# A Mamba block, a gated block and two sign projections on one core: new places for every task, step 0's first product on VectorE, the gate product in PSUM, and step 8's turned product on GpSimd

## The chip, the cores and the metric

One NeuronCore of a Trainium2 chip runs the whole program. The metric is the device time of one execution in microseconds, as the median of the runs shown. Five engines work side by side, each through its own list of instructions, and meet at semaphores: TensorE (PE; PEld is its weight load), VectorE (DVE), ScalarE (ACT), GpSimd (POOL) and SyncE (SP, which here issues the DMAs).

## The reference, cut to what matters

The input x is 2 sequences of 1024 tokens of 128 channels, all float32. Four residual steps follow each other; a layer norm without learned scale stands ahead of each.

```python
x = x + attn_a(layernorm(x))   # state-space block
x = x + layernorm(x) @ sign(W).T
x = x + attn_b(layernorm(x))   # gated linear recurrence, itself with a residual
x = x + layernorm(x) @ sign(W).T

# attn_a: 256 inner channels, 16 states n
x_in, res = split(x @ in_proj_w + in_proj_b)
xc    = silu(conv_b + sum(pad(x_in)[k:k+l] * conv_w[k] for k in range(4)))
d_raw, Bm, Cm = split(xc @ x_proj_w + x_proj_b)          # 16 each
delta = softplus(d_raw @ dt_proj_w + dt_proj_b)
h_n(t) = exp(delta * -exp(A_log)_n) * h_n(t-1) + delta * xc * Bm_n(t)
y(t)  = sum_n h_n(t) * Cm_n(t) + xc * D_skip
out   = y * silu(res) @ out_proj_w + out_proj_b

# attn_b: 256 inner channels
xn = rms_scale * x / (norm(x) / sqrt(128) + 1e-8) * split_scale
K = sigmoid(xn @ W_K);  u, g_in, g_out = split(xn @ W_ugg)
o(t) = K(t-1) * o(t-1) + u * sigmoid(g_in) * (1 - K)
out = o * sigmoid(g_out) @ W_out + x
```

## The kernel before

**Tiling.** A chunk is 512 tokens; there are four chunks (two in each sequence). The 256 inner channels are two halves of 128 partitions. A step is one state n of one chunk: 4 x 16 = 64 steps, numbered through, so steps 0, 16, 32 and 48 begin the chunks. The recurrence of a step is one scan along 512 tokens for each half, on VectorE.

**A step.** ScalarE makes the decays dA (two ACTIVATEs, L764). The input product delta * xc * B is made in one of two ways. For the state in `DIRECT` (n = 0) GpSimd multiplies u = delta * xc by a row of B that a DMA has spread over all partitions (`bxd`, L539). For the other fifteen the product is made turned: u is turned once a chunk (`uTp` on TensorE, `uT` copied out by ScalarE), so that tokens lie on partitions and B_n is one scalar for each partition; ScalarE multiplies in four ACTIVATEs (`bxT`, L754), and TensorE turns the product back into a PSUM bank `bx` (L1048), from which the scan (L1018) reads it. GpSimd multiplies the states by the spread row of C (`hC`, L559; in the last chunk VectorE does so for two steps, L1026), and TensorE sums over the states in PSUM (`yT`, L1223). `BY_POOL` names states whose turned product GpSimd makes instead of ScalarE (L549); it is empty. Rings: 4 turned products, 3 bx banks, 6 decays, 4 state buffers, 4 hC.

**Around the steps.** Stage 1 of a chunk makes its inputs: xln (normalised x), xlnT (turned), xc, proj, dt, softplus in the parts sp, exp, ln, soft, delta, and u, bT, uT. Stage 2 uses its sums: yev, yp, yg (the gate product, L916 to L922), op, x1, ffn1, x2, then the second block: rstd2, xs, base (the residual and the norm in one, four ACTIVATEs of 128x128, L721, the same form as the four of xln, L591), xsp, xsT, the gates gi, u, k, go (their tanh tgi, tk, tgo on ScalarE; w, v, n and yb on VectorE, n being the recurrence's scan), wo, x3, rstd3, ffn2, x4. Stage 1 of the first chunk and stage 2 of the last one run in two half parts.

**Order.** Every engine's list is written by one loop, `in_order` (L364): at place g it writes stage 2's tasks of that place, then stage 1's, then half a step: step s has the places 2s and 2s + 1. A task's place is 32 c + its table's number for stage 1 of chunk c, and 32 (c + 1) + its number for stage 2. An engine waits in order, so a task that isn't ready holds up what stands behind it in that engine's list. The PSUM banks of the tasks are dealt out in the order of places (`bank_plan`, L257). Before, there are three tables for each stage: one for the first chunk or the last, one for its neighbour and one for the rest. In the summation and the multiplication GpSimd and TensorE follow the scan: `hC` of step s at place 2s and 2s + 1, the summation four steps later.

## Time and profile before

| | us |
|---|---|
| median of 3 runs | 338.0 (337.57 to 338.96) |
| profiled execution | 337.83 |
| its span, first to last instruction | 336.1 |
| TensorE busy | 273.1 (81%) |
| ScalarE busy | 276.7 (82%) |
| VectorE busy | 264.6 (79%) |
| GpSimd busy | 246.6 (73%) |

The span is what the trace covers; the rest of the execution lies around it. Busy time counts compute instructions alone. A row of a timeline has its start, its length and, in brackets, the idle time of the engine just ahead of it with what ended that. Neighbouring rows can overlap by a tenth of a microsecond, so the cost of an instruction to its engine is best read from start to start.

### The profile page before, as it was taken

To read this page: it belongs to the slowest core of one execution; us is meant where nothing else is said; L and a number is where in the kernel's file an instruction comes from. 1 tells how busy PE (TensorE), PEld (TensorE's weight loads), DVE (VectorE), ACT (ScalarE), POOL (GpSimd) and SP (SyncE) were. 2 spreads that over 40 slices of the span, in tenths; PEclk is the share of its full clock that TensorE was granted. 3 is DMA by queue.
4 is the path that set the end of the run, shared out by engine and by line. 5 is a ranking of instruction groups with operands and counts; after the bars stand their busy time and mean duration, and the time that the engine had idled before them with its cause. 6 is when DMAs were issued, how large, how long until landed. Compare 5 with 4: busy or idle time off the path is not lost.

```text
span 336.1 us, 5213 instructions
## 1 busy us (share of the span) xinstructions
PE 273.1 (81%) x1640; PEld 208.7 (62%) x1640; DVE 264.6 (79%) x418; ACT 276.7 (82%) x561; POOL 246.6 (73%) x237
## 2 busy tenths in 40 slices
PE   6996799956689899468998799587677986999795
PEld 5653545745556667356665787475456875767784
DVE  2559568765985999637599999829798999997576
ACT  1269998999998999999988999999949799941260
POOL 2073776788999959994979589998795798932742
PEclk9796589997999999958999999969977999999999
DMA  7406003040303212203030303103203015000011
GB/s 221 118 5 262 26 0 125 3 157 8 127 0 125 61 66 85 82 0 125 2 125 0 126 3 136 31 10 117 88 38 125 3 33 156 0 2 0 3 32 32
DMA packets 9487, 22.32 MB, mean 66 GB/s; under 512 B 1322, under 2 KB 6420, under 8 KB 7412
## 3 DMA queue, kind: packets, MB, share of 16 engines
q1 hardware_dynamic: 9172, 21.20, 18.4%
q10 hardware_dynamic: 288, 0.79, 0.8%
q8 instruction: 13, 0.21, 0.3%
q14 instruction: 14, 0.11, 0.1%
HBM read 20.68 MB, written 1.31 MB: 65 GB/s over the span
## 4 chain that ended last, share of the span: by engine, by line
PE 27%; ACT 25%; issue 7%; DVE 5%; POOL 1%; DVEq 0%; ACTq 0%; POOLq 0%
ACT bxT L754 11%; ACT dA L764 7%; PE side L1149 5%; PE yT L1223 5%; PE bx L1048 4%; PE side L1061 3%; DVE hst L1018 2%; PE side L1092 2%; PE side L1048 2%; PE bx L1149 2%; ACT xs L716 1%; PE side L1055 1%; ACT xt L721 1%; ACT scc L667 1%; ACT sca L668 1%
## 5 line engine op out<-in xcount | busy, mean ns | idle before, releaser
L559 POOL TENSOR_TENSOR hC<-hst,crep 128x512 f32<-128x512 f32 x124 | 173.7, 1430 | 31.1 <-DVE hst L1018 21.0
L754 ACT ACTIVATE bxT<-uT,bT 128x256 f32<-128x256 f32 x240 | 101.7, 497 | 0.1
L1048 PE MATMUL bx<-ident,bxT 128*128 128x128 f32 x480 | 70.4, 290 | 31.5 <-ACT bxT L754 21.7
L1048 PEld LDWEIGHTS bx<-ident,bxT 128*128 128x128 f32 x480 | 56.9, 148 | 50.3 <-ACT bxT L754 29.5
L764 ACT ACTIVATE dA<-delta,aneg 128x512 f32<-128x512 f32 x128 | 84.7, 712 | 0.0
L1018 DVE TENSOR_TENSOR_SCAN hst<-dA,bx 128x512 f32<-128x512 f32 x60 | 69.8, 1202 | 16.5 <-ACT dA L764 8.3
L1018 DVE TENSOR_TENSOR_SCAN hst<-dA,hst,bx 128x512 f32<-128x512 f32 x60 | 72.6, 1258 | 12.2 <-ACT dA L764 6.7
L1223 PE MATMUL yT<-ident,hC 128*128 128x128 f32 x512 | 70.1, 285 | 0.0
L1223 PEld LDWEIGHTS yT<-ident,hC 128*128 128x128 f32 x512 | 62.4, 148 | 5.8 <-issue 5.6
L1092 PE MATMUL side<-xlnT,wtap 128*128 128x512 f32 (+1 forms) x64 | 29.8, 606 | 1.4 <-issue 0.9
L1149 PE MATMUL side<-xT,wkg 128*128 128x512 f32 (+1 forms) x60 | 27.0, 562 | 3.2 <-ACT tgi L697 2.2
L453 POOL TENSOR_SCALAR ve<-mv 128x4 f32<-128x4 f32 (+1 forms) x19 | 4.3, 225 | 33.1 <-DVE mv L828 32.4
L456 POOL TENSOR_TENSOR rstd<-ve,powers 128x4 f32<-128x4 f32 (+2 forms) x19 | 20.3, 1069 | 1.6
L1092 PEld LDWEIGHTS side<-xlnT,wtap 128*128 128x128 f32 x64 | 13.1, 216 | 12.4 <-issue 11.1
L825 DVE BATCH_NORM_STATS2 st<-xt 128x6 f32<-128x128 f32 x64 | 14.2, 281 | 5.6 <-DMA xt<-in_L_attn_a_x_dram 5.1
L1149 PEld LDWEIGHTS side<-xT,wkg 128*128 128x128 f32 x60 | 10.4, 197 | 8.2 <-issue 6.0
L689 ACT ACTIVATE xT<-side 128x512 f32<-128x512 f32 (+1 forms) x11 | 5.8, 526 | 9.6 <-PE side L1048 9.6
L539 POOL TENSOR_TENSOR bxd<-u,brep 128x1024 f32<-128x1024 f32 (+1 forms) x5 | 9.6, 1922 | 5.5 <-DVE u L899 5.5
L573 ACT ACT_TABLE_LOAD x9 | 11.5, 1283 | 2.0 <-PEq L1244 1.7
L492 POOL TENSOR_TENSOR delta<-scc,delta 128x1024 f32<-128x1024 f32 (+1 forms) x4 | 8.7, 2174 | 5.9 <-DVE delta L877 5.9
L1055 PE MATMUL side<-ident 128*128 128x128 f32 x76 | 11.4, 318 | 1.6 <-POOL ident L439 1.6
L1055 PEld LDWEIGHTS side<-ident 128*128 128x128 f32 x76 | 10.7, 168 | 2.1 <-POOL ident L439 1.6
(174 smaller groups left out, 395.1 us busy)
## 6 DMA issues: line engine op xcount, KB each, us to landing
crep<-bc_scr SPq DMA_DIRECT2D x16, 1024.0 KB, 4.7
xt<-in_L_attn_a_x_dram SPq DMA_DIRECT2D x4, 256.0 KB, 4.2
brep<-bc_scr SPq DMA_DIRECT2D x4, 256.0 KB, 3.3
out_dram<-xt SPq DMA_DIRECT2D x3, 256.0 KB, 6.2
crep<-in_L_attn_a_conv_w_dram ACTq DMA_DIRECT2D x1, 512.0 KB
wkg<-in_L_attn_b_W_ugg_dram SPq DMA_DIRECT2D x1, 384.0 KB, 4.0
win<-_L_attn_a_in_proj_w_dram ACTq DMA_DIRECT2D x1, 256.0 KB, 3.5
out_dram<-xt SPq DMA_DIRECT2D x2, 128.0 KB, 1.8
```

The lines of the kernel that those rows point to most:

```text
L456: nc.gpsimd.tensor_tensor(rstd[i][:, 0:n, j0:j1], ve[i][:, 0:n, j0:j1], powers[:, 0:n, j0:j1], ALU.pow).then_inc(s_rstd[norm_place(i)], 1)
L559: nc.gpsimd.tensor_tensor(hC[:, s % N_HC, h], states(s)[:, h], crep[:, q % N_CREP, s % PER_CREP, :], ALU.mult).then_inc(hc_done, 1)
L573: act.preload_act_table_set(name)
L754: last = nc.scalar.activation(bxT[:, t % N_BXT, j, :], uT[:, par, j, :], ACT.Copy, scale=bT[:, par, j, n:n + 1])
L764: nc.scalar.activation(dA[:, s % N_DA, h, :], delta[:, par, h, :], ACT.Exp, scale=aneg[:, h, n:n + 1]).then_inc(dA_done, 1)
L825: nc.vector.bn_stats(st[i][:, j, :], src[:, j, :]).then_inc(s_bst[norm_place(i)], 1)
L1018: nc.vector.tensor_tensor_scan(out=states(s)[:, h, :], data0=dA[:, s % N_DA, h, :], data1=src, initial=0.0 if first else kept(s, h), op0=A ...
L1048: last = nc.tensor.transpose(bank[:, j * 128:(j + 1) * 128], src[:, j, :], ident[:, :])
L1055: nc.tensor.transpose(bank[:, 0:128], ident[:, :], ident[:, :])
L1092: last = nc.tensor.matmul(bank[:, 0:n], wtap[:, t, h * 128:(h + 1) * 128], xlnT[:, t0 + t:t1 + t], start=(t == 0), stop=(t == KC - 1))
L1149: nc.tensor.matmul(bank[:, 0:t1 - t0], wkg[:, lo:lo + 128], xT[:, t0:t1], start=True, stop=True).then_inc(ready[h], 1)
L1223: last = nc.tensor.matmul(yT[q][:, j * DI + h * 128:j * DI + (h + 1) * 128], hC[:, r % N_HC, h, t:t + 128], ident[:, :], is_transpose=True ...
```

## The change

It does these things:

- The places: instead of three tables for each stage every part of every chunk has its own (five for each stage), and all numbers are other ones.
- `BY_POOL = (8,)`: the turned product of steps 8, 24, 40 and 56 is made by GpSimd in one TENSOR_TENSOR of 128x1024 (L549 before), issued three steps ahead, at steps 5, 21, 37 and 53, in front of that step's multiplication.
- The product of step 0 (only of the first chunk) is made by VectorE in two parts behind u; `product_made` is the wait for it.
- The gate product stays in the PSUM bank that holds the turned sums, and is multiplied half by half.
- In the last chunk VectorE makes the factor of the second block's norm (a reciprocal instead of a power of -1); in the others GpSimd does, as before.
- The vectors of weights are turned ahead of the first chunk's normalised x, with four dummy matmuls behind it, and the other dummy groups have other lengths.
- Since tasks of neighbouring chunks may now lie closer, waits for buffers of the chunk before are added; those not shown below are of the same kind (ScalarE's xln, rh, pj and xs, TensorE's res).

The places of some tasks, worked out from both tables (chunks are numbered from 0):

| task | before | after |
|---|---|---|
| xlnT of chunk 1 | 3 | -24 |
| xln of chunk 2 | 23 | -22 |
| w0, w1 of chunk 1 | 94, 94 | 98, 103 |
| tgi0, tk0 of chunk 1 | 95, 100 | 98, 94 |
| v0, n0 of chunk 1 | 96, 96 | 99, 101 |
| uT0 of chunk 3 | 98 | 95 |
| base of chunk 1, of chunk 2 | 90, 126 | 109, 176 |

The diff, cut to its core; of the new tables those of chunks 1 to 3 (stage 1) and 1 to 2 (stage 2) are shown.

```diff
 DIRECT = (0,)
-BY_POOL = ()
+BY_POOL = (8,)
...
-S1_FIRST = dict(
...
-S1_EARLY = dict(
...
-S1 = dict(
...
-S2 = dict(
...
-S2_LATE = dict(
...
-S2_DRAIN = dict(
...
+S1 = (
...
+    dict(stats=-89, xlnp=-85, xln=-83, xc0=-80, rstd=-56, xlnT=-56, res0=-46, xb=-31, xc1=-29, res1=-28,
+         xh0=-28, rh0=-27, xc=-27, proj=-25, xh1=-25, rh1=-24, sres=-24, pj=-23, dt0=-22, dt1=-22, bTp=-21,
+         c1=-20, exp=-20, soft=-20, sp0=-20, sp1=-20, bT=-17, delta=-11, ln=-10, uTp0=-9, uTp1=-2, uT0=1,
+         uT1=1),
+    dict(xln=-86, xb=-60, xlnp=-53, res0=-32, xlnT=-32, xc0=-31, rh0=-29, xc1=-27, xh0=-23, res1=-22, xh1=-22,
+         xc=-21, rstd=-20, proj=-18, rh1=-18, pj=-16, sres=-16, dt0=-14, dt1=-14, bTp=-13, soft=-13, c1=-12,
+         exp=-12, sp0=-12, sp1=-12, bT=-11, ln=-11, delta=-9, uTp0=-5, uT0=-1, uTp1=-1, uT1=0, stats=6),
+    dict(xln=-49, xlnp=-47, xlnT=-44, res0=-42, rh0=-38, xc0=-33, xc1=-28, xc=-27, xh0=-27, res1=-25, xh1=-25,
+         proj=-22, rh1=-21, pj=-19, bTp=-18, bT=-15, sres=-15, stats=-15, dt1=-14, dt0=-12, soft=-10, c1=-9,
+         exp=-9, ln=-9, sp0=-9, sp1=-9, delta=-5, uTp0=-3, uTp1=-3, uT0=-1, uT1=1, xb=3, rstd=8),
+)
+S2 = (
...
+    dict(yg=10, yp=10, yev=11, op=12, x1=14, rstd1=15, x1p=15, rstd2=17, x2=17, ffn1=18, x1T=18, gi1=29, k0=29,
+         xsp=29, tgi1=30, tk0=30, xs=30, xsT=30, gi0=32, go1=33, go0=34, k1=34, tgi0=34, u0=34, w0=34, v0=35,
+         tgo1=36, u1=36, n0=37, tk1=39, v1=39, w1=39, yb0=39, n1=41, tgo0=41, yb1=42, wo=44, x3=44, base=45,
+         x3p=45, rstd3=46, ffn2=48, x3T=52, x4=53),
+    dict(yg=8, yp=9, op=10, x1=10, yev=10, rstd1=12, x1p=14, rstd2=18, ffn1=20, x2=20, x1T=25, xsp=26, gi0=29,
+         w1=29, xs=29, gi1=30, u1=30, w0=31, xsT=31, k0=33, u0=33, v0=33, v1=33, k1=34, n0=34, tgi0=35, tgi1=35,
+         go0=37, n1=38, tgo0=38, tk0=38, tk1=38, go1=40, wo=52, yb0=54, yb1=58, tgo1=60, x3p=70, x3=76, base=80,
+         rstd3=102, x3T=102, x4=140, ffn2=147),
...
+)
...
-    at = S1 if c >= 2 else S1_EARLY if c else S1_FIRST
-    return {name: 2 * NS * c + at[name] + (SKEW if j0 else 0) for name in at}
+    return {name: 2 * NS * c + at for name, at in S1[p].items()}
...
-    at = S2 if c < NCH - 2 else S2_LATE if c < NCH - 1 else S2_DRAIN
-    return {name: 2 * NS * (c + 1) + at[name] + (SKEW if j0 else 0) for name in at}
+    return {name: 2 * NS * (c + 1) + at for name, at in S2[p].items()}
...
-WARM = dict(xlnp=24, proj=6, op=6, xsp=30, wo=16)
+WARM = dict(xlnp=24, xc=4, proj=2, op=0, xsp=34, wo=8)
...
+        def product_made(engine, k):
+
+            if k == 0:
+                engine.wait_ge(s_bxfirst, len(FIRST_PARTS))
+            else:
+                engine.wait_ge(bxd_done, k)
...
                 if "rstd1" in now:
+                    if c:
+                        pool.wait_ge(s_x2, c)
                     inverse_std(NORM1, p, j0, j1)
                 if "rstd2" in now:
+                    if c:
+                        pool.wait_ge(s_xs, TJ * c)
+                        pool.wait_ge(s_base, c)
                     inverse_std(NORM2, p, j0, j1)
...
-                    rms_scale(p, j0, j1)
                     if c < NCH - 1:
+                        rms_scale(p, j0, j1)
...
-                if half == 0 and 0 <= a < STEPS and direct(a):
+                if half == 0 and 0 < a < STEPS and direct(a):
                     ca, k = a // NS, direct_before(a)
                     pool.wait_ge(brep_in[k % N_BREP], 16 * (k // N_BREP + 1))
                     if k >= N_BXD:
                         pool.wait_ge(scan_done, 2 * direct_step(k - N_BXD) + 2)
 
-                    for t0, t1 in FIRST_PARTS if a == 0 else [(0, CT)]:
-                        pool.wait_ge(s_u, s1_through(ca) - (t1 < CT))
-                        last = nc.gpsimd.tensor_tensor(bxd[:, k % N_BXD, :, t0:t1], u[:, :, t0:t1],
-                                                       brep[:, k % N_BREP, t0:t1].unsqueeze(1).broadcast_to([128, H, t1 - t0]),
-                                                       ALU.mult)
-                    last.then_inc(bxd_done, 1)
+                    pool.wait_ge(s_u, s1_through(ca))
+                    nc.gpsimd.tensor_tensor(bxd[:, k % N_BXD], u[:, :, :],
+                                            brep[:, k % N_BREP, :].unsqueeze(1).broadcast_to([128, H, CT]),
+                                            ALU.mult).then_inc(bxd_done, 1)
...
-                gate("gi", tgi, s_gip, s_tgi)
-                if "tk0" in now and c:
+                if ("tgi0" in now or "tgi1" in now) and c:
                     act.wait_ge(s_kc, c)
-                gate("k", kb[:, :, 1:1 + CT], s_kp, s_tk)
+                gate("gi", tgi, s_gip, s_tgi, s_yb)
+                gate("k", kb[:, :, 1:1 + CT], s_kp, s_tk, (s_kc, s_kc))
...
+                    if c == 0:
+                        dve.wait_ge(s_u, p + 1)
+                        dve.wait_ge(brep_in[0], 16)
+                        nc.vector.tensor_tensor(bxd[:, 0, :, t0:t1], u[:, :, t0:t1],
+                                                brep[:, 0, t0:t1].unsqueeze(1).broadcast_to([128, H, n]),
+                                                ALU.mult).then_inc(s_bxfirst, 1)
...
                 if "yg" in now:
+                    if c:
+                        dve.wait_ge(s_opp, c)
                     for h in range(H):
                         dve.wait_ge(s_yp, 2 * p + h + 1)
-                        nc.vector.scalar_tensor_tensor(out=yg[:, h, t0:t1], in0=xc[:, c % N_XC, h, t0:t1],
-                                                       scalar=vec[:, R_DSK + h:R_DSK + h + 1], in1=plan["2", p, f"yp{h}"][:, 0:n],
+                        y = plan["2", p, f"yp{h}"][:, 0:n]
+                        nc.vector.scalar_tensor_tensor(out=y, in0=xc[:, c % N_XC, h, t0:t1],
+                                                       scalar=vec[:, R_DSK + h:R_DSK + h + 1], in1=y,
                                                        op0=ALU.mult, op1=ALU.add).then_inc(s_yd, 1)
-                    dve.wait_ge(s_yd, 2 * (p + 1))
                     dve.wait_ge(s_sres, s1_through(c))
-                    nc.vector.tensor_tensor(yg[:, :, t0:t1], yg[:, :, t0:t1], sres[:, par, :, t0:t1],
-                                            ALU.mult).then_inc(s_yg, 1)
+                    for h in range(H):
+                        dve.wait_ge(s_yd, 2 * p + h + 1)
+                        nc.vector.tensor_tensor(yg[:, h, t0:t1], plan["2", p, f"yp{h}"][:, 0:n], sres[:, par, h, t0:t1],
+                                                ALU.mult).then_inc(s_yg, 1)
...
                 if "xs" in now and c == NCH - 1:
+                    dve.wait_ge(s_rstd[2], p + 1)
+                    dve.wait_ge(s_xsp, c)
+                    nc.vector.tensor_tensor(nrm[:, j0:j1], rstd[NORM2][:, 1, j0:j1], rstd[NORM2][:, 0, j0:j1],
+                                            ALU.mult).then_inc(s_nrm, 1)
+                    dve.wait_ge(s_nrm, p + 1)
+                    nc.vector.tensor_scalar(nrme[:, j0:j1], nrm[:, j0:j1], RMS_EPS, None, ALU.add).then_inc(s_nrme, 1)
+                    dve.wait_ge(s_nrme, p + 1)
+                    nc.vector.reciprocal(nrm[:, j0:j1], nrme[:, j0:j1]).then_inc(s_inrm, 1)
+                    dve.wait_ge(s_inrm, p + 1)
+                    nc.vector.tensor_tensor(sxs[:, j0:j1], nrm[:, j0:j1], rstd[NORM2][:, 0, j0:j1], ALU.mult).then_inc(s_sxs, 1)
...
+                        vbank = claim(bx[0], (s_vec, 1))
+                        pe.wait_ge(ld_vec, N_LD_VEC)
+                        nc.tensor.transpose(vbank[:, 0:R_END], vrows[:, :], ident[0:R_END, 0:R_END]).then_inc(s_vps, 1)
                     normalised(pe, p)
                     turn(bank, xln[:, j0:j1, :], s_xlnp)
-                    if c == 0 and t1 == CT:
-                        bank = claim(bx[0], (s_vec, 1))
-                        pe.wait_ge(ld_vec, N_LD_VEC)
-                        nc.tensor.transpose(bank[:, 0:R_END], vrows[:, :], ident[0:R_END, 0:R_END]).then_inc(s_vps, 1)
+                    if p == 0:
+                        keep_warm(bx[1], WARM["xc"])
```

## Rows read from the trace of the kernel before

**Rows 1.** Busy time by stretch: start:end, length, then each engine's busy us (instructions).

```profile
core 0: us, PE busy (x) PEld busy (x) DVE busy (x) ACT busy (x) POOL busy (x), PEclk, DMA share, GB/s
34.54:94.00 59.46, 45.89 (x264) 33.14 (x263) 43.32 (x38) 58.24 (x118) 48.48 (x34) 0.89 0.17 60
94.00:160.86 66.86, 54.83 (x320) 39.75 (x318) 51.78 (x62) 65.21 (x130) 56.52 (x49) 0.92 0.19 68
160.86:231.86 71.00, 61.78 (x376) 46.22 (x376) 59.76 (x84) 67.40 (x134) 61.24 (x51) 0.95 0.19 65
231.86:241.69 9.83, 8.06 (x56) 6.29 (x56) 7.13 (x8) 9.55 (x20) 8.82 (x7) 1.00 0.01 3
241.69:299.20 57.51, 46.29 (x322) 38.94 (x323) 55.88 (x80) 47.73 (x101) 45.96 (x43) 0.94 0.20 65
```

**Rows 2.** ScalarE's timeline, us: start, length, line, what; base to decay, then around step 48.

```profile
218.05 1.63 ACT L721 ACTIVATE xt<-xt,base_off,base_scale 128x128 f32<-128x128 f32 x4
219.59 1.69 ACT L754 ACTIVATE bxT<-uT,bT 128x256 f32<-128x256 f32 x4
221.18 1.32 ACT L764 ACTIVATE dA<-delta,aneg 128x512 f32<-128x512 f32 x2
...
231.38 0.58 ACT L697 ACTIVATE tgi<-side 128x512 f32<-128x512 f32 x1
231.86 1.32 ACT L764 ACTIVATE dA<-delta,aneg 128x512 f32<-128x512 f32 x2
233.09 0.60 ACT L680 ACTIVATE uT<-side 128x512 f32<-128x512 f32 x1
...
237.41 0.60 ACT L697 ACTIVATE kb<-side 128x512 f32<-128x512 f32 x1
238.04 0.63 ACT L733 ACTIVATE kb<-kb 128x512 f32<-128x512 f32 x1
```

**Rows 3.** VectorE's timeline: the first scan, around step 48, and the last multiplication.

```profile
38.07 2.34 DVE L1018 TENSOR_TENSOR_SCAN hst<-dA,bxd 128x512 f32<-128x512 f32 x2 [3.81 <-POOL bxd L539]
...
232.46 1.25 DVE L950 SCALAR_TENSOR_TENSOR tgi<-tgi,side 128x512 f32<-128x512 f32 x2
234.40 2.33 DVE L1018 TENSOR_TENSOR_SCAN hst<-dA,bx 128x512 f32<-128x512 f32 x2 [0.69 <-PE bx L1048]
238.71 0.85 DVE L959 SCALAR_TENSOR_TENSOR tgi<-kb,tgi 128x512 f32<-128x512 f32 x1 [1.97 <-ACT kb L733]
239.59 2.17 DVE L968 TENSOR_TENSOR_SCAN tgi<-kb,scar,tgi 128x512 f32<-128x512 f32 x1
241.69 2.43 DVE L1018 TENSOR_TENSOR_SCAN hst<-dA,hst,bxd 128x512 f32<-128x512 f32 x2
...
248.06 1.25 DVE L968 TENSOR_TENSOR_SCAN tgi<-kb,scar,tgi 128x512 f32<-128x512 f32 x1
...
298.00 1.22 DVE L1026 TENSOR_TENSOR hC<-hst,crep 128x1024 f32<-128x1024 f32 x1
```

**Rows 4.** Groups by form: shapes xcount, then busy us, mean ns, idle before.

```profile
L559 POOL TENSOR_TENSOR hC<-hst,crep 128x512 f32<-128x512 f32 x124 | 173.7, 1430 | 31.1 <-DVE hst L1018 21.0 <-PE yT L1223 9.4
L539 POOL TENSOR_TENSOR bxd<-u,brep 128x1024 f32<-128x1024 f32 x3 | 7.1, 2361 | 5.5 <-DVE u L899 5.5
...
L539 POOL TENSOR_TENSOR bxd<-u,brep 128x512 f32<-128x512 f32 x2 | 2.5, 1264 | 0.0
...
L899 DVE TENSOR_TENSOR u<-delta,xc 128x512 f32<-128x512 f32 x2 | 1.4, 692 | 0.1
```

**Rows 5.** GpSimd's timeline: its multiplications of steps 21 and 53.

```profile
119.71 3.59 POOL L559 TENSOR_TENSOR hC<-hst,crep 128x512 f32<-128x512 f32 x2 [2.35 <-DVE hst L1018]
...
265.10 1.28 POOL L559 TENSOR_TENSOR hC<-hst,crep 128x512 f32<-128x512 f32 x1 [2.35 <-DVE hst L1018]
```

**Rows 6.** ScalarE's timeline: its longest wait behind the lead-in.

```profile
250.31 0.60 ACT L697 ACTIVATE tgo<-side 128x512 f32<-128x512 f32 x1 [4.85 <-PE side L1149]
```

**Rows 7.** VectorE's waits: engine line <- what ended them, us in total, times, longest.

```profile
DVE xs L944 <- POOL sxs L469: 3.3, 2, 2.9
```

More of the change, by code:

```diff
@@ L734, in stage2 @@
                                              bias=0.5).then_inc(s_k[h], 1)
[L735 to L737 removed]
+                gate("go", tgo, s_gop, s_tgo, (s_wop, s_wop))
                 if "x3T" in now:
```

73 lines of the change are left out of this document (41 added, 32 removed).

## The prediction

> **What bounds the kernel now.** I read the table of stretches first [rows 1], because the share of busy time over the whole span mixes three situations. From the first decay instruction to 231.86 us (where the decay of step 48, the first of the last chunk, starts) ScalarE is busy 58.24 + 65.21 + 67.40 = 190.85 of 197.32 us: it sets the pace, and VectorE, GpSimd and TensorE each have more idle time there. From 241.69 (the first scan of step 48) to 299.20 it is the other way round: VectorE is busy 55.88 of 57.51 us and ScalarE only 47.73. Between them lie 9.83 us in which nothing is full: step 48's decay is there, but its scan waits. After 299.20 no engine is full; that is the drain, a chain through all engines.
>
> Then the timelines. ScalarE's shows what a step costs it and what is strung between steps [rows 2]; VectorE's shows why the scan of step 48 is late [rows 3]: the scans of step 47 start at 234.40, and behind them stand v0 and the scan n0 of the stage before (238.71 and 239.59), v0 after 1.97 us of waiting for ScalarE's k gate; only then comes 241.69.
>
> I work from the profiled execution: 336.1 us of span and 1.73 us around it, 337.83 us, which is 0.17 us under the median of the runs, 338.0.
>
> **Step 1: ScalarE's stretch.** A product of a step is four ACTIVATEs that cost it 221.18 - 219.59 = 1.59 us from start to start [rows 2]. Four go; those of steps 8, 24 and 40 lie in this stretch: 3 x 1.59 = 4.77 us. The new places move more: chunk 2's xln from place 23 to -22, in front of step 0, and chunk 1's base from 90 to 109, behind step 48; each is four ACTIVATEs of one form, 219.59 - 218.05 = 1.54 us. Chunk 1's tgi0 goes behind step 48 (place 95 to 98), 231.86 - 231.38 = 0.48 us; its tk0 comes in front of it (100 to 94), with its scaling 0.60 + 0.63 = 1.23 us. Chunk 1's xlnT leaves (3 to -24) and chunk 3's uT0 comes in (98 to 95), two copies of one form, about 0.60 us each. Sum: -4.77 - 1.54 - 1.54 - 0.48 + 1.23 = -7.10 us. Step 48's decay would start at 231.86 - 7.10 = 224.76 if ScalarE's idle time stayed 6.47 us.
>
> It will not stay. Its idle was 1.22, 1.65 and 3.60 us in the three chunks [rows 1], growing as the other engines filled; a shorter stretch with the same work on them resembles the third chunk throughout: 3 x 3.60 = 10.8, 4.3 more. I take +4: 228.8. Bounds: 0, and +8, which is the longest wait of ScalarE that the trace has, 4.85 us [rows 6], not quite twice.
>
> **Step 2: GpSimd's product.** It is one TENSOR_TENSOR 128x1024 of two operands, one of them broadcast. The nearest row is the step 0 product, 2361 ns, and no row of two operands of this size is shorter; the other end is two multiplications of 128x512 at the mean 1430 ns, 2.86 us [rows 4]. I take 2.36. GpSimd's sum in the first stretch is 48.48 + 56.52 + 61.24 = 166.24 us. It gains 3 x 2.36, loses the first step 0 product (two of 1264 ns, 2.53 us) and comes to 170.8 of about 194 us, 88%, still under ScalarE's 184.
>
> The product is issued at step 5 of each chunk in front of that step's multiplication; behind it in the queue stand both multiplications, then TensorE's summation and, through the ring of four states, the scan of step 9. In chunks 1 to 3 GpSimd idled just there, 2.35 us ahead of step 21's multiplication and 2.35 ahead of step 53's (two of three such rows; step 37's is like them), waiting for the scan [rows 5]. The product needs nothing of that scan, so it fills this idle time. I cost it at nothing on the path; with that cover gone it costs 2.36 us of GpSimd's queue a chunk. Its own waits, for uT and for a free turned buffer (step 4 summed into its banks), are over by then, since step 4's scan has run.
>
> The other waits that the change adds are for buffers of the chunk before. The tightest is GpSimd's rstd2 of chunk 2 (place 114) on chunk 1's base at ScalarE (109); behind it stand step 57's multiplications. ScalarE issues base some five places, two and a half steps, earlier, so I cost these at nothing; if it is late, one base, 1.54 us, of GpSimd's queue. The loads of B and C rows stay on SyncE, and start with pj, which moves to an earlier place in chunks 1 to 3 (for chunk 1 from 13 to 9).
>
> VectorE's two-input instructions do feel GpSimd: scan n0 took 2.17 us at 239.59, while its like at 248.06 took 1.25 [rows 3]. So a difference of 0.92 us lies in my rows already, and GpSimd's present instructions are mostly the shorter multiplication. Beside this row stands the Trainium skill, SBUF — State Buffer, section Who interferes with whom: a VectorE instruction with two SBUF inputs and a GpSimd instruction reading SBUF exclude each other, and the later one is blocked for the whole of the other. By that rule a 2.36 us product can block for 2.36; by the row it would be 0.92. The rule speaks against the change and is a rival below.
>
> **Step 3: the lead-in.** VectorE's first scan waited 3.81 us for GpSimd's step 0 product [rows 3]; now VectorE makes it as two instructions of the form of u, 692 ns each [rows 4]. That wait goes, but what is late next is ScalarE, which starts its stretch when delta is made and not when the product is. Meanwhile 1.54 + 0.60 us of moved work stand in front of step 0. I take 0; bounds -3.81 (ScalarE too gets the whole wait) and +2.14 (none of the moved work is covered).
>
> **Step 4: from step 48 to the last multiplication.** v0 and n0 now stand behind step 48's scans (96 to 99 and 101), and the two w as well (94 to 98 and 103). So the 9.83 us go: the scan follows its decay pair (1.32 us) or step 47's scans. I take 2.0 us after the decay starts, 230.8; bounds 1.3, and 9.83 if something else holds it. VectorE's load behind that grows by what moved in: 1.25 (the pair w) + 0.85 (v0) + 2.17 (n0) = 4.27 us [rows 3]. The stretch was 298.00 + 1.22 - 241.69 = 57.53 us; now 61.8. ScalarE isn't in the way: 47.73 busy before, less one product and base of chunk 2 (moved to place 176), plus base of chunk 1. The last multiplication ends at 230.8 + 61.8 = 292.6 instead of 299.22: -6.6 us.
>
> **Step 5: the drain.** The product in PSUM replaces one 128x1024 instruction by two of 128x512: even, and it falls together with the rest of the gate. The last chunk's normalisation factor moves from GpSimd to VectorE, which waited 3.3 us in two waits for it [rows 7]; but GpSimd's own first instructions for it remain, and chunk 2's base (1.54 us) and the second half's inverse deviation behind the first half's base come into this part. I take -1.0; bounds -3.3 and +3 (about twice that base).
>
> **Sum:** 337.83 - 6.6 - 1.0 = 330.2 us; with 0.17 for the median, 330.4.
>
> **Rivals.**
> (a) The scan of step 48 stays held as now, by another wait (u, TensorE's turns, the step 0 product): 228.8 + 9.83 + 61.8 = 300.4, +1.2; with the drain and the median's 0.17, 338.2, no change. For it: at place 93 TensorE now turns xs and makes gi1 and k0 in front of step 46's summation. Against: the three instructions that fill the hold are moved behind it.
>
> (b) GpSimd becomes the bound: it keeps its 197.32 - 166.24 = 31.1 us of idle and has 170.8 of work, so the first stretch takes 201.9 us; step 48 starts at 236.4, the scan at 238.4, the last multiplication ends at 300.2; 338.0. For it: its idle time is waiting in a ring with the scans and not slack. Against: ScalarE was busy 98% in the first chunk with GpSimd at 82%.
>
> (c) A VectorE instruction of two inputs waits for the whole product: in the last chunk the product (place 106) meets n1 and yb1 (105 and 106), and VectorE is the path there: +2.36 us, 332.8. In the first stretch VectorE has 197.32 - 154.86 = 42.5 us of idle to take it. For it: n0 lengthened by 0.92. Against: the product may start after n1. This is what the page's rule of step 2 would do here.
>
> (d) The slower side: the new places put TensorE's and VectorE's instructions one or two places ahead of the ScalarE instruction that they wait for (gi in front of xsT, v0 in front of tk0, yb0 in front of tgo0). If that lets the ring run dry, ScalarE waits as it did at 250.31, 4.85 us [rows 6], once more in each of chunks 1 and 2, and the hold ahead of step 48 stays: 224.76 + 9.7 + 9.83 + 61.8 = 306.1, +6.9; in all 343.9. It decides once more than 11.7 us are lost, which is what steps 1, 4 and 5 give with no added idle (224.76 + 2.0 + 61.8 = 288.6, 10.7 before 299.22, and the drain's 1.0); here 17.5 are. For it: the one place where the trace has such a loop cost that much. Against: all idle time of ScalarE up to step 48 is 6.47 us now.
>
> **How the numbers follow.** My forecast 0.62, (a) 0.09, (b) 0.08, (c) 0.08, (d) 0.13. No change means within 0.5%, about 1.7 us, what a measurement of this kernel can tell. Faster: the forecast without 0.03 for its upper end, (c), and half of (a) and (b), which land a little lower: 0.62 - 0.03 + 0.08 + 0.08 = 0.75; same: the other half and that end, 0.11; slower: (d) and 0.01 of what is left, 0.14. The forecast's own range is 324 to 335: 3 us of idle, 3 of the scan's start and 2 of the drain either way, not all at once. The range to hold 8 in 10 takes in (a) to (c): 323 to 338.5; (d) and the lucky ends stay out.
>
> **What would show it.** ScalarE: 224 ACTIVATEs in the group of bxT where there were 240; its first stretch near 194 us. GpSimd: a group bxT of four at 2.3 to 2.5 us, each just ahead of a step 5 multiplication, with less idle behind. VectorE: first scan some 2.5 us earlier, the scan of step 48 within 3 us of its decay, 60 to 63 us from there to the last multiplication. Wrong would be: step 48's decay later than 234, a hold behind it of over 5 us, GpSimd products over 3 us, or a drain over 37 us.

## The result, and the profile after

The changed kernel takes 329.6 us in the median of four runs (327.86 to 333.58) beside 338.5 us for the kernel before (337.57 to 340.6); the ratio is 0.971 (95% interval 0.964 to 0.978). Run again beside the experiments it took 331.0 us (328.6 to 333.73) and the kernel before 340.1 us, ratio 0.972 (0.965 to 0.979). The profile read here is of this second time, an execution of 332.31 us with a span of 330.6 us and a mean clock of 0.928, because the first profiled execution (333.58 us, span 331.8, mean granted clock 0.913) was a slow one; it is used beside runs whose clock in the lead-in was as low.

The lead-in is the time up to the first decay, ScalarE's stretch the time from there to the decay of step 48, and the hold the time from that decay to step 48's scan.

Busy time by stretch after, cut at the first decay, at steps 16, 32 and 48, and at the last multiplication (columns as in [rows 1]):

```profile
core 0: us, PE busy (x) PEld busy (x) DVE busy (x) ACT busy (x) POOL busy (x), PEclk, DMA share, GB/s
0.00:37.73 37.73, 32.91 (x117) 21.64 (x118) 21.09 (x71) 19.95 (x43) 11.88 (x28) 0.82 0.46 141
37.73:94.00 56.27, 41.74 (x247) 33.07 (x246) 44.21 (x37) 55.05 (x110) 45.94 (x32) 0.88 0.17 63
94.00:166.50 72.50, 62.23 (x362) 45.02 (x361) 61.23 (x69) 68.71 (x136) 66.75 (x54) 0.93 0.18 63
166.50:231.00 64.50, 55.29 (x364) 43.08 (x363) 57.69 (x81) 60.59 (x118) 58.91 (x49) 0.95 0.20 71
231.00:294.22 63.22, 52.18 (x357) 42.05 (x356) 61.73 (x85) 53.09 (x112) 57.26 (x50) 0.97 0.18 59
294.22:330.60 36.38, 28.69 (x190) 23.56 (x188) 28.65 (x94) 12.56 (x33) 10.73 (x20) 1.00 0.05 16
```

Up to 231.00 ScalarE still has the least idle time of all engines, and VectorE from there: 61.73 of 63.22 us. The row of 9.83 us in which nothing was full [rows 1] has no counterpart. VectorE's timeline after, the rows that answer [rows 3], and two of the drain:

```profile
38.68 2.34 DVE L1071 TENSOR_TENSOR_SCAN hst<-dA,bxd 128x512 f32<-128x512 f32 x2
...
230.09 2.33 DVE L1071 TENSOR_TENSOR_SCAN hst<-dA,bx 128x512 f32<-128x512 f32 x2 [2.00 <-PE bx L1101]
232.34 4.01 DVE L1071 TENSOR_TENSOR_SCAN hst<-dA,hst,bxd 128x512 f32<-128x512 f32 x2
...
242.72 1.25 DVE L1021 TENSOR_TENSOR_SCAN tgi<-kb,scar,tgi 128x512 f32<-128x512 f32 x1
...
292.99 1.23 DVE L1079 TENSOR_TENSOR hC<-hst,crep 128x1024 f32<-128x1024 f32 x1
...
309.29 0.16 DVE L987 TENSOR_TENSOR nrm<-rstd 128x2 f32<-128x2 f32 x1
...
310.08 0.60 DVE L997 TENSOR_SCALAR xs<-xt,mv,sxs 128x128 f32<-128x128 f32 x2
```

The first scan waits no more (3.81 us before); step 48's scan follows step 47's at once, 1.34 us behind its decay at 231.00, and the scan n0 that stood in front of it now comes at 242.72. ScalarE's timeline around it, which answers [rows 2]:

```profile
229.29 1.32 ACT L796 ACTIVATE dA<-delta,aneg 128x512 f32<-128x512 f32 x2
230.52 0.58 ACT L710 ACTIVATE uT<-side 128x512 f32<-128x512 f32 x1
231.00 1.32 ACT L796 ACTIVATE dA<-delta,aneg 128x512 f32<-128x512 f32 x2
232.23 0.58 ACT L729 ACTIVATE tgi<-side 128x512 f32<-128x512 f32 x1
```

Both turned copies of chunk 3 stand in front of step 48's decay now and the gate tgi0 behind it, as the places have it. The groups that answer [rows 4], with ScalarE's turned products (shapes xcount, then busy us, mean ns, idle before):

```profile
L586 POOL TENSOR_TENSOR hC<-hst,crep 128x512 f32<-128x512 f32 x124 | 174.3, 1436 | 23.8 <-DVE hst L1071 17.0 <-PE yT L1279 6.2
L576 POOL TENSOR_TENSOR bxT<-uT,bT 128x1024 f32<-128x1024 f32 x4 | 8.6, 2154 | 0.0
L567 POOL TENSOR_TENSOR bxd<-u,brep 128x1024 f32<-128x1024 f32 x3 | 7.1, 2380 | 0.0
...
L786 ACT ACTIVATE bxT<-uT,bT 128x256 f32<-128x256 f32 x224 | 94.9, 497 | 0.0
```

ScalarE's waits for the tgo gates, which answer [rows 6] (us in total, times, longest):

```profile
ACT tgo L729 <- PE side L1205: 0.5, 1, 0.5
```

The wait of 4.85 us is gone. The four products, one of 128x1024 for each chunk, cost GpSimd 8.6 us; its idle time ahead of the multiplications fell from 31.1 to 23.8 us, 7.3 us, and the multiplications themselves stayed at 1436 ns (1430 before).

The two profiled executions, 336.1 and 330.6 us of span, part by part:

| part | forecast | before | after | difference |
|---|---|---|---|---|
| start to first decay | 0 | 34.54 | 37.73 | +3.19 |
| first decay to decay of step 48 | -3.06 | 197.32 | 193.27 | -4.05 |
| to step 48's scan | -7.83 | 9.83 | 1.34 | -8.49 |
| to the end of the last multiplication | +4.27 | 57.53 | 61.88 | +4.35 |
| drain | -1.0 | 36.88 | 36.38 | -0.50 |
| sum | -7.6 | 336.1 | 330.6 | -5.5 |

### The profile page after: what moved, and what is told of

Its sections match the earlier page's. It is cut to its first block and busy times, and to the rows that moved or that the text cites. A ratio compares the mean times of both kernels' runs of the same rounds, so it can differ in the third digit from the quotient of the medians.

```text
span 331.8 us, 5239 instructions
## 1 busy us (share of the span) xinstructions
PE 276.1 (83%) x1630; PEld 209.9 (63%) x1630; DVE 273.1 (82%) x433; ACT 270.2 (81%) x545; POOL 253.4 (76%) x231
## 5 line engine op out<-in xcount | busy, mean ns | idle before, releaser
L586 POOL TENSOR_TENSOR hC<-hst,crep 128x512 f32<-128x512 f32 x124 | 176.6, 1455 | 21.5 <-DVE hst L1071 13.9
L786 ACT ACTIVATE bxT<-uT,bT 128x256 f32<-128x256 f32 x224 | 95.6, 508 | 0.0
L1101 PE MATMUL bx<-ident,bxT 128*128 128x128 f32 x480 | 69.7, 289 | 23.4 <-ACT bxT L786 16.5
L1279 PE MATMUL yT<-ident,hC 128*128 128x128 f32 x512 | 71.1, 286 | 1.2 <-ACT ysb L737 1.1
L1205 PE MATMUL side<-xT,wkg 128*128 128x512 f32 (+1 forms) x64 | 29.7, 577 | 3.7 <-ACT xT L719 1.9
L1146 PE MATMUL side<-xlnT,wtap 128*128 128x512 f32 (+1 forms) x64 | 27.8, 579 | 0.0
L1205 PEld LDWEIGHTS side<-xT,wkg 128*128 128x128 f32 x64 | 11.1, 198 | 10.7 <-issue 7.3
L1114 PE MATMUL side<-opw,yg 128*128 128x128 f32 x56 | 8.3, 309 | 3.5 <-issue 3.5
L1108 PE MATMUL side<-ident 128*128 128x128 f32 x68 | 9.8, 307 | 1.6 <-POOL ident L461 1.6
L885 DVE SCALAR_TENSOR_TENSOR xc<-scd,sca 128x1024 f32<-128x1024 f32 (+1 forms) x5 | 5.2, 1040 | 7.2 <-ACT scd L653 7.2
```

Of the source, the lines that this page charges most:

```text
L586: nc.gpsimd.tensor_tensor(hC[:, s % N_HC, h], states(s)[:, h], crep[:, q % N_CREP, s % PER_CREP, :], ALU.mult).then_inc(hc_done, 1)
L786: last = nc.scalar.activation(bxT[:, t % N_BXT, j, :], uT[:, par, j, :], ACT.Copy, scale=bT[:, par, j, n:n + 1])
L1101: last = nc.tensor.transpose(bank[:, j * 128:(j + 1) * 128], src[:, j, :], ident[:, :])
L1114: last = nc.tensor.matmul(bank[:, j * D:(j + 1) * D], lhsT[:, h, j * 128:(j + 1) * 128], rhs[:, h, :], start=(h == 0), stop=(h == H - 1))
L1146: last = nc.tensor.matmul(bank[:, 0:n], wtap[:, t, h * 128:(h + 1) * 128], xlnT[:, t0 + t:t1 + t], start=(t == 0), stop=(t == KC - 1))
L1205: nc.tensor.matmul(bank[:, 0:t1 - t0], wkg[:, lo:lo + 128], xT[:, t0:t1], start=True, stop=True).then_inc(ready[h], 1)
```

## Experiments

The same cuts in every run's profile. "Clock" is the clock granted to TensorE from 10 to 20 us, which varies from one execution to the next; 1.00 is the upper level, 2.4 GHz, all the time. Behind 20 us the clock can differ between runs that are alike here. The times of e1, e2 and e6 were taken beside those of the changed kernel (e0), the others beside the kernel before alone, so the others are compared with the changed kernel by their ratio to the kernel before; its own ratio is 0.972 (0.965 to 0.979).

| kernel | clock | first decay | to decay 48 | to its scan | to last mult. | drain |
|---|---|---|---|---|---|---|
| before | 0.83 | 34.54 | 197.32 | 9.83 | 57.53 | 36.88 |
| after | 1.00 | 37.73 | 193.27 | 1.34 | 61.88 | 36.38 |
| after, first profile | 0.74 | 40.87 | 191.29 | 1.34 | 61.93 | 36.37 |
| product back (e1) | 0.71 | 39.63 | 195.77 | 1.34 | 62.33 | 36.63 |
| product alone (e2) | 1.00 | 32.57 | 195.41 | 9.82 | 56.03 | 36.87 |
| old places (e6) | 0.73 | 35.27 | 194.24 | 9.73 | 55.84 | 37.22 |
| first half's places old (e7) | 1.00 | 32.15 | 214.69 | 3.73 | 63.46 | 36.37 |
| second half's places old (e8) | 0.93 | 37.93 | 216.32 | 9.62 | 59.18 | 37.15 |
| tap behind turn (e3) | 0.91 | 37.03 | 195.01 | 1.34 | 61.81 | 36.31 |
| tap and dt (e4) | 1.00 | 35.73 | 195.56 | 1.35 | 62.27 | 36.39 |
| product doubled (e10) | 1.00 | 36.74 | 196.18 | 2.77 | 66.63 | 36.68 |
| last product back (e12) | 0.72 | 41.16 | 191.28 | 1.34 | 62.33 | 36.39 |
| norm in stretch (e13) | 0.72 | 41.31 | 191.05 | 1.34 | 62.28 | 36.32 |
| early product (e14) | 0.84 | 39.91 | 190.32 | 1.35 | 62.31 | 36.31 |

### The changed kernel once more (e0)

No edit.

> The changed kernel as it is, profiled once more. Its first profile has the first decay at 40.87 us (34.54 before), 191.3 us from there to the decay of step 48, 1.34 us to that step's scan, 61.9 us to the last multiplication and a drain of 36.4 us. Theory A: the lead-in is longer by its order of work (TensorE's tapped product of chunk 1 stands in front of the turn of chunk 0's u, and ScalarE waits for it): the first decay comes at 38 to 41 us again, and the time is 328 to 330 us. Theory B: that profile's lead-in was long because TensorE was granted a lower clock in it (0.74 and 0.77 from 10 to 30 us, 0.83 and 0.85 before): the first decay comes within 1.5 us of 34.54.

331.0 us; first decay at 37.73 us, neither 34.54 nor 40.87. Both theories have a part: with the places of before the first decay comes at 32.57 (e2, clock 1.00) and 35.27 (e6, 0.73), with the new ones at 37.73 (1.00) and 40.87 (0.74). At these clocks the new places come 5.2 and 5.6 us later, and one execution or another differs by 2.7 to 3.1 us. The second pair is the better one: its clocks are alike up to 35 us (0.54 and 0.56 from 25 to 30, 0.50 and 0.50 from 30 to 35). In the first pair after's clock falls earlier (0.61 beside 0.97 from 20 to 25 us), so some of its 5.2 us may be clock.

### What the parts of the change are worth (e1, e2, e6)

Product back, from the changed kernel:

```diff
-BY_POOL = (8,)
+BY_POOL = ()
```

> ScalarE makes the turned product of step 8 again, at the changed kernel's places. Theory A (ScalarE's stretch is the bound, and GpSimd's product lies in GpSimd's idle time): three products at 1.59 us lie in the stretch, so 4.8 us longer, less at most 2 us that ScalarE's idle time gives back: +3 to +5 us, 332 to 335 us. Theory B (the product on GpSimd costs what it saves, because VectorE's two-input instructions wait for it and GpSimd's queue is late): within 1 us of the changed kernel, or faster. VectorE's pair of scans that took 4.04 us at 233.50 and its additions of 2.0 to 2.3 us would be shorter by B, the same by A.

333.4 us, ratio to before 0.981 (0.976 to 0.986) where the changed kernel of the same runs has 0.972. Theory A by the profile: beside after's first profile, whose clock in the lead-in is like, ScalarE's stretch is 195.77 - 191.29 = 4.48 us longer, near the 4.8 of three products. The time is 2.4 us longer, a little under theory A's 3 to 5. And VectorE's pair of scans at step 48 took 3.87 us with no product on GpSimd at all, 4.01 to 4.04 with it: the product is not what lengthens them.

Product alone, from the kernel before:

```diff
-BY_POOL = ()
+BY_POOL = (8,)
```

> The kernel before with this one edit: GpSimd makes the turned product of step 8 of each chunk; places, step 0 product and gate product stay. Theory A: ScalarE's stretch loses 3 x 1.59 = 4.8 us, part of which turns into idle time since GpSimd's queue gains 7.1 us in it (88 per cent busy); the hold of 9.83 us ahead of step 48 and the lead-in stay: -2 to -5 us, 333.5 to 336.5 us. Theory B: GpSimd is bound to the scans by the ring of states, and its 7.1 us go on the path: no gain, 338 us or more.

334.5 us, ratio 0.984 (0.979 to 0.990): theory A. But ScalarE's stretch fell by 1.9 us only, not by 4.8: its busy time fell by 4.4, and 2.5 of that became idle time. Of the 5.4 us between the two profiles 1.5 came in the last chunk, whose product left too, and 2.0 in the lead-in, which the edit leaves as it was and whose clock was higher. The hold of 9.82 us stayed. How much of the 5.6 us between the medians is the product's is not separated further.

Old places, in the changed code:

```diff
-S1 = ( ... five tables ... )
+S1 = (S1_FIRST, {n: a + 2 for n, a in S1_FIRST.items()}, S1_EARLY, S1_REST, S1_REST)
-S2 = ( ... five tables ... )
+S2 = (S2_REST, S2_REST, S2_LATE, S2_DRAIN, {n: a + 2 for n, a in S2_DRAIN.items()})
```

> The changed kernel's code with the places of the kernel before: GpSimd's product of step 8, VectorE's step 0 product, and the gate product in PSUM stay. Theory A (most of the gain comes from the new places: they take the hold of 9.83 us ahead of step 48 away and take 3.5 us of moved work out of ScalarE's stretch, and pay some of it back in the lead-in): 333 to 336 us, first decay at 33 to 36 us, and the hold is there again with over 5 us. Theory B (the gain comes from the moved product and step 0 product, the places only move waits): within 1.7 us of the changed kernel, 328 to 331 us.

334.1 us, ratio 0.984 (0.980 to 0.989), and the hold is there with 9.73 us: theory A. The same two rows stand in front of step 48's scan again, VectorE's timeline:

```profile
236.21 0.90 DVE L1001 SCALAR_TENSOR_TENSOR tgi<-kb,tgi 128x512 f32<-128x512 f32 x1 [1.91 <-ACT kb L756]
237.14 2.17 DVE L1010 TENSOR_TENSOR_SCAN tgi<-kb,scar,tgi 128x512 f32<-128x512 f32 x1
```

Beside the product alone (334.5) this adds VectorE's step 0 product, the gate product in PSUM and the other dummy matmuls, which together are worth nothing that can be measured: the first scan's wait got shorter (1.65 us from decay to scan, 3.53 before), but ScalarE, not the scan, sets the pace there. The new places are worth the other 334.1 - 331.0 = 3.1 us on top of the product. Without it (e1) the places and the rest are worth 340.1 - 333.4 = 6.7 us, and the product without them 340.1 - 334.5 = 5.6; together they are worth 9.1 us and not 12.3, so the two overlap.

### Are the two tables worth something by themselves? (e7, e8)

```diff
 e7: -S1 = ( ... new ... )   +S1 = ( ... places of before ... )   (S2 new)
 e8: -S2 = ( ... new ... )   +S2 = ( ... places of before ... )   (S1 new)
```

> The changed kernel with the places of the first half (the table S1, lead-in included) as in the kernel before and those of the second half (S2) new. Theory A (the new S1 costs about 5 us in the lead-in, 37.7 us to the first decay beside 32.6 in the run with the product alone, both at the full granted clock up to 20 us; the new S2 alone takes the hold of 9.8 us ahead of step 48 away): first decay at 32.5 to 35.5 us, step 48's scan within 3 us of its decay, 325 to 328.5 us, faster than the changed kernel. Theory B (the two tables belong together: S2's new places need the first half done as early as S1 now does it): the hold or new waits of ScalarE come back, 331 us or more.

> The changed kernel with S1's places new and S2's as before. Theory A: the lead-in stays long (first decay at 37.5 to 41 us) and the hold ahead of step 48 is back at 9 to 10 us: 336 to 340 us, that is the 334.1 us of the run with both tables old and about 4 us for the lead-in, less up to 1.5 us for the normalisation of chunk 2 that leaves ScalarE's stretch. Theory B: S1 and not S2 takes the hold away: 328 to 332 us.

352.1 us (ratio 1.041, 1.036 to 1.047) and 359.8 us (1.064, 1.058 to 1.071). My theory A was wrong for the times by 24 and 20 us. What it said of the parts came true: S2 takes most of the hold away (3.73 us with it, 9.62 without), S1 makes the lead-in long (37.93 with it, 32.15 without). The loss lies between: ScalarE's stretch is 21 to 23 us longer. Its longest waits there, e7 and then e8 (timelines):

```profile
136.73 1.65 ACT L760 ACTIVATE xs<-xt,xs_off,sxs 128x128 f32<-128x128 f32 x4 [5.18 <-POOL xs_off L551]
```

```profile
153.01 1.26 ACT L758 ACTIVATE xs<-xt,xs_off,sxs 128x128 f32<-128x128 f32 x3 [8.21 <-POOL xs_off L549]
```

ScalarE reaches xs before GpSimd has made its factor, and stands. In the kernel before this wait was 0.4 us in all, and in after it comes once, 3.1 us, behind step 48. These two waits are only a part of ScalarE's idle time in the stretch, some 23 us in e7 and 31 us in e8; e8 has another of 8.0 us for TensorE at 227.33. A place is where an engine's queue holds a task, and in these two runs each table did badly without the other half that it was made for. Which of the some hundred moved tasks is to blame was not taken apart.

### Is the long lead-in a loss? (e3, e4, e13)

e3 puts chunk 1's first tapped product (xc0, the convolution's taps as matmuls) behind the turn of chunk 0's u on TensorE; e4 also moves a product of chunk 0's step sizes (dt1) forward; e13 puts chunk 2's normalisation (xln) behind step 0 on ScalarE.

```diff
 e3: -         dict(stats=-89, xlnp=-85, xln=-83, xc0=-80, ...
     +         dict(stats=-89, xlnp=-85, xln=-83, xc0=-31, ...
 e4: as e3, and
     -         res0=-71, xln=-70, dt1=-67, res1=-64, ...
     +         res0=-71, xln=-70, dt1=-72, res1=-64, ...
 e13: -    dict(xln=-86, xb=-60, xlnp=-53, ...
      +    dict(xln=-58, xb=-60, xlnp=-53, ...
```

> The changed kernel with one place moved: TensorE's tapped product of chunk 1's first half (eight matmuls, 6.57 us in the first profile of after and 5.34 us in the second) stands behind the turn of chunk 0's u and not in front of it. Theory A (it is what makes the lead-in long): ScalarE's last wait there goes (1.64 and 0.42 us in the two profiles) and with it 1.5 to 3 us: 327 to 329 us. Theory B (ScalarE is late by its own waits ahead of that, 1.21 + 2.10 + 0.56 us, and by 2.3 us of moved work; TensorE's product lies beside it): 0 to 0.5 us, and what TensorE now does at steps 0 to 2 makes step 1's turned products late: 329 to 333 us.

> As the run with the tapped product behind the turn, and TensorE also makes the second half's step sizes of chunk 0's second part in front of the two gate products that stood ahead of them. Theory A (ScalarE's chain in the lead-in is held by TensorE's order): ScalarE's wait of 2.10 us for these step sizes goes, 1 to 2.1 us faster than that run. Theory B (the wait only moves to the gate products, which ScalarE then waits for): within 0.7 us of that run.

> The changed kernel with the normalised input of chunk 2 (four ACTIVATEs of ScalarE, 1.54 us) behind step 0 again, at place 6 of the run where it now stands at -22. Theory A (what moves from behind step 0 to in front of it is not covered there, ScalarE has it on its path either way): the first decay comes 1 to 2 us earlier, step 48's decay and the time stay within 0.8 us of the changed kernel's. Theory B (in the lead-in it lies beside ScalarE's waits for TensorE): the first decay stays, and step 48's decay and the time are 1.5 us later.

333.9 us (ratio 0.989, 0.982 to 0.995), 332.0 us (0.980, 0.973 to 0.987) and 332.3 us (0.983, 0.977 to 0.988); none is faster than the changed kernel (0.972, 0.965 to 0.979), and e3 is slower. e4's first decay comes 2.0 us earlier than after's, with the same clock up to 20 us but a higher one from 20 to 35, and its decay of step 48 at 231.29 (after 231.00). Its ScalarE, timeline:

```profile
35.73 1.33 ACT L796 ACTIVATE dA<-delta,aneg 128x512 f32<-128x512 f32 x2
...
50.33 0.69 ACT L645 ACTIVATE sca<-side,hcb 128x512 f32<-128x512 f32 x1 [2.67 <-PE side L1146]
```

TensorE's tapped products were only pushed back, and ScalarE waits for them at step 3, 2.67 us (the same wait, as long, is in e3); after has no wait there. That is theory B in e3. In e4 the first decay did come earlier, as theory A has it, but step 48's decay did not. In e13 the first decay does not come earlier (41.31 beside 41.16 in e12 and 40.87, like clocks), which is theory B: that normalisation lay beside a wait. Yet the 1.54 us do not show behind step 0 either (stretch 191.05 beside 191.28), which is theory A: it took the place of idle time there (5.3 us beside 7.1). Each theory had one half.

### How far the move can go (e10, e12, e14)

```diff
-BY_POOL = (8,)
+BY_POOL = (8, 12, 24, 28, 40, 44, 56, 60)   # e10
+BY_POOL = (8, 24, 40)                       # e12
+BY_POOL = (4, 8, 24, 40)                    # e14
...
-    return s % NS in BY_POOL
+    return s in BY_POOL
...
```

The lines left out count the products ahead of a step from the longer list.

> The changed kernel with two turned products of each chunk on GpSimd, those of steps 8 and 12. Theory A (up to step 48's decay ScalarE is still the bound with 204.3 of 231.0 us busy and 7.9 us idle in its stretch; GpSimd is not, though close: 45.9 of 56.3, 66.8 of 72.5 and 58.9 of 64.5 us busy in the three parts of that stretch): three more products of 1.59 us leave it, GpSimd gets about 2 us more in each part (47.9, 68.8, 60.9), and the step 48 decay comes 2 to 4.8 us earlier: 326 to 330 us. Theory B (in chunks 1 and 2 GpSimd is full, 92 and 91 per cent, and tied to the scans by its ring): the gain of chunk 0 is given back in chunks 1 and 2, and the last chunk, where VectorE and GpSimd set the pace, loses up to 2 us: 330 to 334 us.

340.6 us, ratio 1.006 (1.002 to 1.010): the gain is gone, and it is a little slower than the kernel before, worse than theory B's 330 to 334. In chunk 0 ScalarE does gain (step 16's decay at 91.0, after 94.0, of which 1.0 from the lead-in). Then, GpSimd and VectorE of e10 (timelines):

```profile
90.02 2.36 POOL L567 TENSOR_TENSOR bxd<-u,brep 128x1024 f32<-128x1024 f32 x1
92.35 7.41 POOL L586 TENSOR_TENSOR hC<-hst,crep 128x512 f32<-128x512 f32 x6
100.92 5.84 POOL L586 TENSOR_TENSOR hC<-hst,crep 128x512 f32<-128x512 f32 x4 [1.16 <-DVE hst L1071]
```

```profile
93.79 8.23 DVE L1071 TENSOR_TENSOR_SCAN hst<-dA,hst,bxd 128x512 f32<-128x512 f32 x2
101.94 4.76 DVE L1071 TENSOR_TENSOR_SCAN hst<-dA,hst,bx 128x512 f32<-128x512 f32 x4
```

All instructions of one form, by tile (ns of one: shortest/median/longest), e10:

```profile
L1071 DVE TENSOR_TENSOR_SCAN hst<-dA,hst,bxd x4: 1253/2108/7054, 93.8 to 237.6; 128x512 f32<-128x512 f32 x4
```

One scan of step 16, 1253 ns when undisturbed, took 7054 ns: it began at 93.79, when the second of GpSimd's row of six multiplications had just begun, and that row ran without a gap from 92.35 to 99.76; the scan ended about 1.1 us behind it. The scans behind it that read bx in PSUM kept their length (the four from 101.94, 4.76 us, 1.19 from start to start). In after, whose pair is at 96.83, scans and multiplications took turns and the pair took 3.48 us (3.64 in the kernel before). The price is passed on, TensorE and then ScalarE of e10:

```profile
103.25 1.11 PE L1101 MATMUL bx<-ident,bxT 128*128 128x128 f32 x4 [3.19 <-DVE hst L1071]
```

```profile
111.82 1.08 ACT L737 ACTIVATE ysb<-yT 128x512 f32<-128x512 f32 x2 [7.08 <-PE yT L1279]
```

ScalarE waits 7.08 us for the sum of step 15 (2.35 in after), 4.7 us more: the products of two chunks save 3.2. The last chunk loses as much again, 66.63 us from step 48's scan to the last multiplication where after has 61.88. There GpSimd's queue was late, VectorE of e10 behind the product at 283.15:

```profile
286.36 2.45 DVE L1071 TENSOR_TENSOR_SCAN hst<-dA,hst,bx 128x512 f32<-128x512 f32 x2 [2.96 <-POOL hC L586]
290.62 2.45 DVE L1071 TENSOR_TENSOR_SCAN hst<-dA,hst,bx 128x512 f32<-128x512 f32 x2 [1.82 <-PE bx L1101]
```

So the second product costs in two ways: through the scan that stands, and through multiplications that come late. How the 11 us or so by which e10 lies above the changed kernel (ratios 1.006 and 0.972) divide between them was not taken apart.

The Trainium skill, SBUF — State Buffer, section Who interferes with whom, has it that a VectorE instruction with two SBUF inputs contends with a GpSimd instruction that reads SBUF, and that the order of issue decides which of the two blocks. The trace agrees on the inputs: the scan with bxd in SBUF stood, and those with bx in PSUM did not. On the order it goes further: the scan stood 5.8 us, also for four multiplications that began after it.

> The changed kernel with the product of step 56, the last chunk's, on ScalarE again (steps 8, 24 and 40 stay on GpSimd). Theory A (the last chunk is VectorE's, 61.7 of 63.2 us busy, and the product costs it nothing): the stretch from step 48's scan to the last multiplication stays within 0.7 us of 61.9 us, the time within 1 us of the changed kernel's. Theory B (VectorE's two-input instructions wait for the whole product): that stretch is 1.5 to 2.4 us shorter, and so is the time.

330.1 us, ratio 0.976 (0.970 to 0.982), with 62.33 us from step 48's scan to the last multiplication (61.88 and 61.93 in after): theory A, a gain from taking the last chunk's product off GpSimd does not show.

> The changed kernel with GpSimd's products at steps 4, 8, 24 and 40, where the run with the doubled product had them at 8 and 12 of each chunk: the second product of chunk 0 stands where GpSimd idles (2.08 us ahead of step 2's multiplication), no chunk after it has a second one, and step 56 is ScalarE's, as in the run with the last product back (330.1 us). Theory A (what the doubled product lost came from GpSimd's unbroken row of six multiplications, 7.41 us, beside which VectorE's scan of step 16 stood still; a product in idle time keeps the 1.59 us of ScalarE): the pair of scans of step 16 takes about 3.5 us and not 8.2, ScalarE reaches step 14 some 1.6 us earlier, 328 to 330 us. Theory B (any second product of a chunk makes the sum of step 15 late, which ScalarE waited 2.35 us for at 110.14): that wait grows by 1.6 us or more, step 48's decay comes no earlier than now, 330 to 333 us.

331.1 us, ratio 0.984 (0.977 to 0.992). The early product, GpSimd's timeline, and step 16's pair of scans, VectorE's:

```profile
46.68 1.90 POOL L576 TENSOR_TENSOR bxT<-uT,bT 128x1024 f32<-128x1024 f32 x1
```

```profile
96.19 3.44 DVE L1071 TENSOR_TENSOR_SCAN hst<-dA,hst,bxd 128x512 f32<-128x512 f32 x2
```

Theory A for the mechanism: the pair is back at 3.44 us, the wait for step 15's sum is 1.44 us, and ScalarE's stretch, 190.32, is the shortest of all, 0.96 us under e12's. For the time it is not shown: 331.1 us lies in theory B's range, 1 us lies below what these runs tell apart, and no version beat the changed kernel.

## Why the prediction was right or wrong

**The time** was forecast at 330.4 and is 329.6 (331.0 the second time), and the range holds it. The sum behind it was not that good: against its own profiled execution it said -7.6 us, and the two profiles say -5.5. The medians differ by 8.9 us. The changed kernel's other three executions of that time ran at a higher granted clock than either of its profiled ones (0.932 to 0.942), which no step forecast; how much of the 8.9 us this makes is not shown (below). That the time hides the miss of step 3 is luck.

**Step 1, ScalarE's stretch**, has its size: busy 55.05 + 68.71 + 60.59 = 184.35 us where 190.85 - 7.10 = 183.75 was forecast, idle 8.92 where 10.47 was; 193.27 us where 194 was. That the product is the main part holds: without it the stretch is 4.48 us longer (e1).

**Step 2, GpSimd's product**: three of 1.90 to 1.91 us and one of 2.89, 2154 ns in the mean, where I took 2361 and gave 2.3 to 2.5 us as the sign; its work in the stretch 45.94 + 66.75 + 58.91 = 171.6 us (170.8 forecast). That it is hidden holds at one product a chunk with the new places, as its idle time fell by 7.3 of the product's 8.6 us and ScalarE's stretch keeps the gain (e1). With the old places more than half of it turned into idle time of ScalarE (e2), and e10 shows how near the edge it was.

**Step 3, the lead-in, is the step that failed.** I took 0, with bounds of -3.81 and +2.14. It is +3.19 between the profiles, and 5.6 at like clocks (40.87 - 35.27). The wait of VectorE's first scan went, as the step has it, but the scan came at 38.68 and not some 2.5 us before 38.07; what the step mis-sized is the work moved in front of the first decay. Busy time up to the first decay, the kernel before and then the product alone:

```profile
0.00:34.54 34.54, 26.92 (x108) 19.49 (x108) 20.00 (x68) 17.65 (x37) 12.31 (x29) 0.84 0.48 152
```

```profile
0.00:32.57 32.57, 25.75 (x108) 18.57 (x108) 20.03 (x68) 17.68 (x38) 12.33 (x29) 0.88 0.52 161
```

ScalarE has 19.95 - 17.68 = 2.3 us more in after, about my upper bound of 2.14, and the other 2.9 us are idle time, for which I had no term since I counted only what moved on ScalarE; the pair with like clocks, after's first profile and e6, has 2.3 and 3.3. TensorE has 32.91 - 25.75 = 7.2 us more in front of the first decay (6.6 in that pair), most of it the tapped product of chunk 1 (place 4 before, -48 now), and ScalarE waits for TensorE there. Which of the moved tasks brings the idle time is open: with the tapped product and dt1 moved (e4) the first decay still comes at 35.73, beside 32.57 in e2. And none of e3, e4 and e13 made the kernel faster. Counted from the start of the span ScalarE has 208.5 us of work before step 48's decay in the kernel before, 204.1 with the product alone and 204.3 in after: the new places took none of it away, they carried it over the start of the stretch. Steps 1 and 3 should have been one step, from the start of the span; of the 7.10 us of step 1 the 2.14 us that moved to the front were no gain.

**Step 4**: the hold is 1.34 us (2.0 forecast, bound 1.3). That the second half's old places set it is shown by e6 and e8, which bring 9.7 and 9.6 us back; that among them it is v0 with its wait and n0 is read from the rows, which are the same in e6. The stretch behind it is 61.88 (61.8 forecast), but two misses of this sum cancel, which is luck: what moved in lengthens VectorE's work by 3.2 us and not 4.27 (the two w add 1.4, n0 1.25 instead of 2.17, v0 and v1 together 0.6), and step 48's pair of scans takes 1.6 us more than before, for which I had no term.

**Step 5**: -0.5 us where I took -1.0. VectorE makes the factor between 309.29 and 310.08 without a wait, so the 3.3 us of waiting went; what in the drain took their place was not taken apart.

**Rivals.** (a) and (b) did not come: no hold, and GpSimd idle for 21.7 us of the stretch. A second product a chunk brings (b) in part: in e10's last chunk VectorE waits for GpSimd. (c) is refused for the product itself (e1, e12), but its mechanism is at work on the scans that read bxd: 4.01 us for step 48's pair where 2.43 was the time before [rows 3], and 3.9 to 4.4 in all profiles with the new places of the second half but not with the old. These are the 1.6 us of step 4. (d) did not come with these tables. With one of them replaced ScalarE did stand for long, but its longest waits, 5.18 and 8.21 us, are for GpSimd's factor, which is not the loop that (d) describes.

## What to carry to other kernels

Cut the span where the bounding engine changes, and count an engine's work from the start of the span to each cut: work that a reordering carries in front of a cut is not saved, and each engine that it moves on has to be counted, not only the one that is bound. An instruction given to an idle engine is free only while it does not close that engine's gaps, since another engine may be living on them. Two tables of places that were made together cannot be judged with one of them old.
